# Fills of an attention kernel computed on 64-row halves of TensorE instead of on all 128 rows

**Profiler page.** How to read it: one execution, slowest core, us unless ns; L and a number is a source line. 1 busy time by engine, 2 the same in 40 slices (tenths; PEclk the granted TensorE clock), 3 DMA queues, 4 the chain that set the end, 5 groups by cost and what they waited for, 6 DMA issues and landing times.

```text
span 1050.6 us, 16566 instructions
## 1 busy us (share of the span) xinstructions
PE 998.5 (95%) x5840; PEld 502.1 (48%) x5840; DVE 826.7 (79%) x1524; ACT 653.7 (62%) x1231; POOL 296.6 (28%) x414
## 2 busy tenths in 40 slices
PE   5899999999999999999999999999999999999893
PEld 4654444433344444454354454555444345554782
DVE  6488977899899888887998887676788996631578
ACT  3106777677777767767767767555676776566142
POOL 4123443345153433000543413020441112102600
PEclk9967999999999999999998999999999999999997
DMA  6933124122512331121512421021312110001504
GB/s 248 181 100 76 40 79 124 37 76 46 121 33 71 92 117 31 44 77 36 117 32 72 136 87 54 9 74 36 78 32 72 32 32 2 12 32 63 228 1 160
DMA packets 58146, 78.56 MB, mean 75 GB/s; under 512 B 20816, under 2 KB 39120, under 8 KB 57040
## 3 DMA queue, kind: packets, MB, share of 16 engines
q1 hardware_dynamic: 57872, 77.11, 25.7%
q10 hardware_dynamic: 192, 0.39, 0.3%
HBM read 44.97 MB, written 27.26 MB: 69 GB/s over the span
## 4 chain that ended last, share of the span: by engine, by line
PE 84%; DVE 11%; DMA 2%; issue 1%; ACT 1%; ACTq 0%; SPq 0%; DVEq 0%
PE acc L488 23%; PE scoresT L469 18%; PE scores L446 15%; DVE max_half L824 7%; PE scoresT L503 5%; PE scoresT L505 4%; PE scoresT L504 4%; PE scoresT L513 2%; PE scoresT L522 2%; PE scoresT L515 2%; PE scoresT L514 2%; PE scoresT L549 2%; PE scores L503 1%; PE scores L505 1%; PE scores L504 1%
## 5 line engine op out<-in xcount | busy, mean ns | idle before, releaser
L824 DVE TENSOR_REDUCE max_half<-scores 128x1 f32<-128x512 f32 x1024 | 645.1, 682 | 135.5 <-PE scores L446 134.6
L705 ACT ACTIVATE probs<-scoresT 128x512 f32<-128x512 f32 x1024 | 546.5, 600 | 192.6 <-PE scoresT L469 191.2
L446 PE MATMUL scores<-stack 48*128 48x512 f32 x1024 | 282.0, 439 | 15.4 <-DVE max_half L824 11.5
L488 PE MATMUL acc<-probs,v_now 128*32 128x512 f32 x2048 | 274.9, 609 | 0.0
L469 PE MATMUL scoresT<-stack 51*128 51x512 f32 x1024 | 261.0, 480 | 2.0 <-ACT probs L705 1.4
L469 PEld LDWEIGHTS scoresT<-stack 51*128 51x128 f32 x1024 | 106.5, 186 | 219.4 <-ACT probs L705 182.0
L446 PEld LDWEIGHTS scores<-stack 48*128 48x128 f32 x1024 | 138.7, 190 | 118.2 <-DVE max_half L824 106.4
L488 PEld LDWEIGHTS acc<-probs,v_now 128*32 128x32 f32 x2048 | 40.7, 108 | 78.7 <-issue 48.0
L1287 POOL TENSOR_SCALAR max_parts<-neg_max 128x16 bf16<-128x16 f32 x31 | 6.3, 203 | 241.5 <-DVE neg_max L833 223.8
L503 PE MATMUL scoresT<-f_hi,w_hi 128*128 128x512 f32 x134 | 59.6, 445 | 4.7 <-DVE f_lo L892 4.7
L1173 POOL TENSOR_SCALAR f_hi<-whole 128x512 fp32r<-128x512 f32 x36 | 22.8, 633 | 138.9 <-ACT whole L738 116.9
(11 more groups left out here) (220 smaller groups left out, 968.5 us busy)
## 6 DMA issues: line engine op xcount, KB each, us to landing
stack<-halves SPq DMA_DIRECT2D x378, 64.0 KB, 2.9
halves<-parts SPq DMA_DIRECT2D x32, 512.0 KB, 2.8
x<-in_x SPq DMA_DIRECT2D x4, 1024.0 KB, 8.0
xn<-in_x SPq DMA_DIRECT2D x3, 1024.0 KB, 6.0
x_spill<-x SPq DMA_DIRECT2D x3, 1024.0 KB, 4.3
pre_spill<-attn SPq DMA_DIRECT2D x12, 256.0 KB, 2.0
stack<-pre_spill SPq DMA_DIRECT2D x3, 1024.0 KB, 6.9
probs<-x_spill SPq DMA_DIRECT2D x12, 256.0 KB, 9.6
```

The costliest lines, as they stand in the source:

```text
L446: mm(scores[m % BANKS][:, :], q_of(slot, h)[0:STACK, kt * P:(kt + 1) * P], k_of(slot, h)[0:STACK, kh * HALF:(kh + 1) * HALF], start=True, ...
L488: one = mm(acc[j:j + 32, :], v_now[:, kt, head * VW:head * VW + 32], probs[:, step % (LAG + 1), h, qh * HALF:(qh + 1) * HALF], start=(kt = ...
L705: run(probs[:, step % (LAG + 1), h, qh * HALF:(qh + 1) * HALF], scoresT[ph.turn(m)[0]], ACT.Exp).then_inc(exp_done, 1)
L824: v.tensor_reduce(max_half[:, hp % 2, col:col + 1], scores[m % BANKS][:, :], AX.X, ALU.max).then_inc(scores_used, 1)
```

**Timings so far.**

| what | before |
| --- | --- |
| time, median of 3 runs | 1053.41 us (1052.48 to 1061.6) |
| time of the profiled execution | 1052.47 us |
| span of the profiled execution | 1050.6 us |
| TensorE (PE) busy | 998.5 us, 95%, 5840 matmuls |
| TensorE weight load (PEld) busy | 502.1 us, 48% |
| VectorE (DVE) busy | 826.7 us, 79% |
| ScalarE (ACT) busy | 653.7 us, 62% |
| chain that ended last | PE 84%, DVE 11%, DMA 2% |

**Task.**

```python
h = layernorm(x) * (1 + ca) + sa
q, k, v = h @ Wq.T + bq, h @ Wk.T + bk, h @ Wv.T + bv      # 16 heads of 16 features
probs = softmax(q @ k.T / 4) * col_scale                   # 0.5 for key 0, else 1
x = x + ga * ((probs @ v) @ Wo.T + bo)
h = layernorm(x) * (1 + cb) + sb
# ffn: a gated recurrence over the 4 batches, c starts from in_c
f, i = sigmoid(h @ wf.T + c @ uf.T + bf), sigmoid(h @ wi.T + c @ ui.T + bi)
c = f * c + i * tanh(h @ wc.T + c @ uc.T + bc)             # one step for each batch
out = x + gb * tanh(h @ wo.T + c_final @ uo.T + bo)
```

**Patch.** Each fill that lies in the ring takes two neighbouring banks, an even and an odd one, and writes 256 columns of each. A projection is done in two sweeps: the first multiplies the rows 0 to 63 for the first bank and the rows 64 to 127 for the second, the second sweep the other way round. Between the two sweeps stand the scores 2 and 3 of the step, and the second waits for the first by a semaphore. A transposing fill transposes the upper and the lower 64 rows of each block separately, into the two banks. The readers of the fills on ScalarE and VectorE read both banks; maxT is read by two copies, norm by two reciprocals. Fills outside the ring (prologue, tail, the late ones of the last batch) stay as they are.

```diff
             ring += [4 * i + n for n in range(4)]
-            if i in at and at[i] not in self.late:
-                ring.append(at[i])
+            if self.shares_ring(i):
+                ring += [self.at[i], self.at[i]]
...
-        scoresT = [pb(f"scoresT{i}", [P, HALF]) for i in range(TURNS)]
+        scoresT_pair = [pb(f"scoresT{i}", [P, 2, HALF]) for i in range(TURNS // 2)]
+        scoresT = [scoresT_pair[i // 2][:, i % 2, :] for i in range(TURNS)]
...
                 place, prior = ph.turn(user)
+                if not isinstance(user, int):
+                    place, prior = ph.second_turn(user)
...
+            def project_by_halves(dst, moving, swap):
+                for n, (weights, features) in enumerate(moving):
+                    for t in range(2):
+                        g = slice(TILE * (t ^ swap), TILE * (t ^ swap) + TILE)
+                        one = mm(dst[:, t, :], weights(t)[g], features(t)[g], start=(swap, n) == (0, 0),
+                                 stop=(swap, n) == (1, len(moving) - 1))
+                return one
...
+            def project(ph, name, k, swap):
+                dst = bank(ph, name, k)
+                if swap == 0:
+                    take_turn(ph, (name, k))
...
+                if swap == 1:
+                    pe.wait_ge(first_sweep, sweeps[ph.b, name, k])
+                project_by_halves(dst, list(products), swap).then_inc(full if swap else first_sweep, 1)
...
+            def transpose_by_halves(ph, dst, name, k):
...
+                for c in range(4):
+                    for n, g in enumerate((upper, lower)):
...
+                        one = nc.tensor.transpose(dst[:, n, c * TILE:(c + 1) * TILE], src, ident[g, g])
+                return one
...
                     if not ph.in_a_row(i):
                         for n in (2, 3):
                             exponents(ph, i, n)
+                    halves = ph.shares_ring(i) and ph.by_halves(*ph.at[i])
+                    if halves:
+                        project(ph, *ph.at[i], swap=0)
                     if maxima_run(ph, i):
                         for n in (2, 3):
                             max_scores(ph, i, n)
-                    if i in ph.at:
+                    if halves:
+                        project(ph, *ph.at[i], swap=1)
+                    elif i in ph.at:
                         fill(ph, *ph.at[i])
```

More of the change, by code:

```diff
@@ L92 @@
 FEATURES = ("oT", "hT", "h2T")
+PROJECTIONS = ("qk", "v", "wo", "gate", "pre")
 BY_ACT = ("maxT", "oT", "hT", "h2T", "qk", "gate", "mod_rows")
@@ L114, in __init__ @@
         self.places = [self.place(n) for n in range(len(self.plan))] if self.by_turns else []
-        late = [(name, k) for i, name, k in self.plan if i is not None and not maxima_run(self, i)]
-        self.late = late
+        self.late = [(name, k) for i, name, k in self.plan if i is not None and not maxima_run(self, i)]
+        self.at = {step: (name, k) for step, name, k in self.plan}
         self.ring = self.turn_of_banks()
         self.features = [(name, k) for _, name, k in self.plan if name in FEATURES]
-        self.at = {step: (name, k) for step, name, k in self.plan}
     def of_steps(self):
@@ L153, in turn_of_banks @@
             return []
-        at = {i: (name, k) for i, name, k in self.plan}
         ring = []
@@ L157, in turn_of_banks, with shares_ring, by_halves, in_pair @@
             ring += [4 * i + n for n in range(4)]
-            if i in at and at[i] not in self.late:
-                ring.append(at[i])
+            if self.shares_ring(i):
+                ring += [self.at[i], self.at[i]]
         assert all(isinstance(user, int) for user in ring[-TURNS:])
         return ring
+    def shares_ring(self, i):
+        return i in self.at and self.at[i] not in self.late
+    def by_halves(self, name, k):
+        return self.in_pair(name, k) and name in PROJECTIONS
+    def in_pair(self, name, k):
+        return not self.by_turns and (name, k) not in self.late
     def in_a_row(self, i):
-        return i - 1 not in self.at or self.at[i - 1] in self.late
+        return not self.shares_ring(i - 1)
     def turn(self, user):
         n = self.ring.index(user)
+        return (n - len(self.ring)) % TURNS, self.ring[n - TURNS] if n >= TURNS else None
+    def second_turn(self, user):
+        n = self.ring.index(user) + 1
         return (n - len(self.ring)) % TURNS, self.ring[n - TURNS] if n >= TURNS else None
@@ L347, in adaln_layer @@
         pv_done = sem("pv_done")
+        first_sweep = sem("first_sweep")
         acc_used = sem("acc_used")
@@ L396, in adaln_layer @@
         before, first, mid, last, after = phases()
+        halved = [(ph.b, name, k) for ph in (first, *map(mid, range(1, BATCH - 1)), last)
+                  for _, name, k in ph.plan if ph.by_halves(name, k)]
+        sweeps = {projection: n + 1 for n, projection in enumerate(halved)}
         def q_of(slot, h):
@@ L416, in bank, with two_halves @@
                 return scores[ph.late.index((name, k)) % BANKS]
+            if ph.in_pair(name, k):
+                return scoresT_pair[ph.turn((name, k))[0] // 2][:, :, 0:D]
             return scoresT[ph.turn((name, k))[0]]
+        def two_halves(ap):
+            return ap if len(ap.shape) == 3 else by_token(ap)
         def qk_before(ph, name):
@@ L457, in take_turn @@
                     wait_read(ph, *prior)
-                return scoresT[place]
+                return scoresT[ph.turn(user)[0]]
             def exponents(ph, i, n):
@@ L517, in project_tokens, with feature_products @@
                 return one
+            def project_by_halves(dst, moving, swap):
[5 more added lines that the diff above has]
+                return one
+            def feature_products(et, operands):
+                rows_of = slice(et * P, (et + 1) * P)
+                for hi, lo, u in operands:
+                    for dt in range(DT):
+                        for w, f in ((w_hi, hi), (w_hi, lo), (w_lo, hi)):
+                            yield (lambda t, w=w, u=u, dt=dt: w[:, u, dt, rows_of],
+                                   lambda t, f=f, dt=dt: f[:, dt, t * D:(t + 1) * D])
@@ new lines, in token_products @@
+            def token_products(u, k):
+                for dt in range(DT):
+                    for f, w in ((f_hi, w_hi), (f_hi, w_lo), (f_lo, w_hi)):
+                        yield (lambda t, f=f, dt=dt: f[:, dt, (2 * k + t) * P:(2 * k + t + 1) * P],
+                               lambda t, w=w, dt=dt: w[:, u, dt, :])
+            def project(ph, name, k, swap):
+                dst = bank(ph, name, k)
+                if swap == 0:
+                    take_turn(ph, (name, k))
+                if name == "qk":
+                    th = k % 2
+                    if swap == 0:
+                        pe.wait_ge(split_features, ph.split("hT", 2 * th + 1))
+                    half = slice(th * HALF, (th + 1) * HALF)
+                    products = feature_products(k // 4, [(f_hi[:, :, half], f_lo[:, :, half], WQ + k // 2 % 2)])
+                elif name == "gate":
+                    th, et, gate = k // 6, k // 3 % 2, k % 3
+                    half = slice(th * HALF, (th + 1) * HALF)
+                    operands = [(f_hi[:, :, half], f_lo[:, :, half], WF + gate)]
+                    if swap == 0:
+                        pe.wait_ge(split_features, ph.split("h2T", 2 * th + 1))
+                    if ph.b > 1:
+                        operands.append((cell_hi, cell_lo, UF + gate))
+                        if swap == 0:
+                            pe.wait_ge(cell_split, 2 * (ph.b - 2) + th + 1)
+                    products = feature_products(et, operands)
+                else:
+                    source, u = {"v": ("hT", WV), "wo": ("oT", WO), "pre": ("h2T", WX)}[name]
+                    if swap == 0:
+                        pe.wait_ge(split_features, ph.split(source, 2 * (k // 2) + 1))
+                    products = token_products(u, k)
+                if swap == 1:
+                    pe.wait_ge(first_sweep, sweeps[ph.b, name, k])
+                project_by_halves(dst, list(products), swap).then_inc(full if swap else first_sweep, 1)
@@ L523, in transpose_tokens @@
                                               ident[:, :])
+                return one
+            def transpose_by_halves(ph, dst, name, k):
+                th, dt = divmod(k, 2)
+                if name == "norm":
+                    pe.wait_ge(acc_used, GROUPS * ph.b + k)
+                elif name == "maxT":
+                    pe.wait_ge(max_split, GROUPS * ph.b + k + 2)
+                elif name == "hT":
+                    pe.wait_ge(ln_done[0], 2 * (ph.b + 1) + th + 1)
+                elif name == "h2T":
+                    pe.wait_ge(ln_done[1], 2 * (ph.b - 1) + th + 1)
+                upper, lower = (slice(TILE * n, TILE * n + TILE) for n in range(2))
+                if name == "maxT":
```

(57 more changed lines are left out.)

**Forecast.** The prediction took TensorE to set the pace, busy 95% of the span with 84% of the chain of waits. It summed 1053 - 27 + 26, near 1052, less 2 us of VectorE stalls, to 1050 us, range 1022 to 1082.

**After the run.** The kernel now needs 0.94% more time.

The changed kernel takes 1066.89 us (median of 12 runs, 1054.11 to 1069.27); the kernel before took 1053.95 us in the runs beside it (median of 12, 1049.14 to 1061.6). The ratio is 1.0094, with a 95% interval of 1.0063 to 1.0125: slower by about 1%. The two medians are 13 us apart, the means of the runs 10 us; the kernel after has more of its runs near its upper end.

A forecast was written before the change was run, and what follows sets the result against it.

The forecast's parts named there:

- a projection saves 0.3 us: Projections in the ring: without changes of matmul shape each saves 0.3 us, about 89 of them, 27 us off.
- a transposing fill behind another fill would wait for ScalarE: Exponents at transposing fills: with two of four banks taken, TensorE waits about 0.35 us, some 75 times, 26 us back.
- emptied VectorE stalls: TensorE's stalls on VectorE: emptying them was to give 2 us.
- the sum is 3 us to the faster side: Whole kernel: 1053 - 27 + 26, near 1052, and 2 us from VectorE stalls, so 1050 us.
- four times as many projection instructions: Projections, strongest way to slower: pairs issuing in 0.15 us in place of 0.12 add 32 us, 1082 us.

**Why the prediction was wrong.**

The main cause of the slowdown is the second bank that each transposing fill now holds in a ring of only four. It was shown by giving that bank back: with the projections by halves and the transposing fills as before, in one bank, the kernel took 1036.5 us, 1.6% less than before; with the same whole transposes holding two turns of the ring it took 1061.84 us.

- **That a projection saves 0.3 us by keeping to the half-height shape, 27 us for 89 of them: right.** Projection steps went from 4.30 to 4.02 us, 26 us in all. A pair of half-height matmuls of 256 columns took 0.12 us.
- **That a transposing fill behind another fill would wait for ScalarE by about 0.35 us, 26 us for 75 of them: this is the step that failed, by its size.** The mechanism was right: TensorE's wait for the Exp went from 1.4 to 16.7 us in all, and the second exponents tile now starts behind the second Exp. But the steps grew by 0.42 us, from 3.00 to 3.42, and there were 78 of them: 33 us. The prediction's own rows give it: the second Exp ends 1.69 us after the pair began, TensorE used to arrive after 1.26, and 1.69 - 1.26 is 0.43, not 0.35; no reason is given for the smaller figure.
- **That emptied VectorE stalls would give 2 us: wrong.** TensorE waited 11.5 us for VectorE's maxima before and 11.6 after; steps with neither a projection nor a transposing fill took 3.42 and 3.39 us behind a fill (1 us in all) and else 2.78 us in both.
- **That the sum is 3 us to the faster side, 1050 us: wrong in its sign.** Two terms of nearly 30 us were set against each other, so an error of 7 us in the wait was enough to turn it. With the measured terms it is -26 + 33 - 1 = +6 us. At the same granted clock the runs agree: straight lines of time against clock through them give 1061.6 us after and 1056.1 before at 0.970, 5.5 us more.
- **The clock was no term of the sum.** In the profiled execution TensorE ran at the 1.2 GHz level for 30 us, nearly all of it in transposing steps; by the steps' means this stretch cost some 11 us, against 4 us in one stretch before. The Trainium skill's page "TensorE: Matmul & The Clock Gate" (Part 1) names two levels of the clock, 1.2 and 2.4 GHz. The granted clock of 0.50 and 1.00 in the stretches here agrees. What let the clock fall is not shown. In single executions the clock fell behind a wait of 1.2 us for VectorE and stayed low for 30 us in the changed kernel, about 10 with whole transposes in two turns and about 3 with whole transposes in one, which is a hint and no proof; and with a VectorE task moved from just ahead of that stretch to two steps earlier, the changed kernel's runs still lay between 0.967 and 0.977. Nor is it shown that the change itself lowers the clock: with that edit the changed kernel had much the same waits in all and a median clock of 0.971, against 0.9635 for the change as it stands.
- **That four times as many projection instructions may not issue fast enough: it did not come.** Four instructions of a pair, two weight loads and two matmuls, passed in 0.12 us. Only the first pair of a sweep often took 0.22. The range up to 1082 us rested on this way to slower, so it is luck that it also holds the 1066.89 us, which came by another way.

So of the 13 us between the medians, some 6 are the steps: the second bank's cost net of the projections' gain. The rest goes with a lower clock in most of the runs, and the cause of that stays open.

**What to carry to other kernels.**

Where a ring of buffers is shared by two kinds of users, count for each of them which earlier user it waits for; one more place for one kind moves every later wait by one, and the users that come soonest (here the short transposing fills) pay for it, while the long ones hide it. Give the second bank only to the fills that gain by it: here the projections gained 26 us by it, and the steps of the transposing fills lost 33: transposing by halves made them no shorter than whole transposes did (3.42 us in both). When a sum is the difference of two large terms, look at how exact each is before its sign is believed, and compare runs at the same granted clock.

**What the runs showed of the hardware.**

- Two half-height matmuls on the two halves of the rows, 256 columns each, with a weight load each, passed in 0.12 us, as long as a full-height matmul of 256 columns in the kernel before (0.12 us from start to start in its trace).
- The granted clock over the span went from 0.960 to 0.979 between runs of one and the same kernel, with 1069 and 1054 us: 0.8 us for each thousandth. It stayed at the 1.2 GHz level for 30 us in one execution, and in the 26 us of these that were read off TensorE shows as busy throughout (26.00 of 26.00 us).
